# Attention on eight cores: exponentials four steps behind the maxima, without zero products at the turn

## The edit

`LEAD` goes from 3 to 4, so step i works on exponentials i - 12 instead of i - 11, and the loop (`LAST`) has one step more. The side work stays at its step numbers. At the first step of each unit's exponentials TensorE no longer runs four zero products ahead of the wait for `max_set`. Zero products at the start, at `j == 0` and at the end stay.

```diff
 STEPS = NP * 8
-LEAD = 3
+LEAD = 4
 FIRST_E = 8 + LEAD
 LAST = STEPS + FIRST_E
...
 WARM_UP = 16
-TURN_FILL = 4
 END_FILLERS = 24
...
                         if 0 <= j < STEPS:
                             b = next_bank()
                             if first and g == 0:
-                                for _ in range(TURN_FILL):
-                                    zero_product(b)
                                 pe.wait_ge(max_set, 8 * (j // 8 + 1))
                             exp_fill(j, g, 0, b)
```

## The computation

```python
attn = jnp.einsum('bhqd,bhkd->bhqk', query, key) / scale
attn = jax.nn.softmax(attn, axis=-1)
out = jnp.einsum('bhqk,bhkd->bhqd', attn, value)
x = _layernorm(x + out @ Wo_w + Wo_b)
x = _layernorm(x + mx_fp6(x) @ mx_fp6(weight).T + bias)
```

## The kernel as it stood

| what | value |
|---|---|
| time, median of 3 | 146.51 us (145.99 to 146.95) |
| profiled execution, its own time | 145.71 us |
| its span, slowest core (core 5) | 143.9 us |
| spans of the eight cores | 142.7 to 143.9 us |
| TensorE matmul busy | 123.1 us (85%) |
| VectorE busy | 104.8 us (73%) |
| ScalarE busy | 89.7 us (62%) |
| GpSimd busy | 37.3 us (26%) |
| `pmax` reductions, VectorE, x64 | 75.6 us, 1216 ns each |
| exponentials, ScalarE, x128 | 68.4 us, 605 ns each |
| zero products, TensorE, x73 | 19.1 us, 404 ns each |

### Profiler output for the unedited kernel

The page is one execution under the profiler, slowest core; times in us unless marked ns, Lnnn a source line. Parts: engine busy times, 40 slices in busy tenths (PEclk is TensorE's granted clock), DMA queues, the critical chain, the costliest instruction groups (busy, mean ns, idle before and its releaser), DMA issues.

```text
span 143.9 us, 3139 instructions; the slowest of 8 cores (142.7 to 143.9 us)
## 1 busy us (share of the span) xinstructions
PE 123.1 (85%) x1178; PEld 50.4 (35%) x1178; DVE 104.8 (73%) x191; ACT 89.7 (62%) x174; POOL 37.3 (26%) x121
## 2 busy tenths in 40 slices
PE   7968687899999999989799899899899989998040
PEld 2544233364535332333233233234233323363020
DVE  3146456797688669588989989988976886079953
ACT  4035567646793988599399499499499498700010
POOL 7200000060024006187862502502701721102000
PEclk9999999999999999999999999999999999999955
DMA  4983332247998300000002300000000000000001
GB/s 118 136 285 120 83 108 80 83 132 155 128 138 91 126 5 2 0 5 2 0 7 52 101 14 0 0 0 5 2 0 5 0 0 5 0 0 0 2 0 36
DMA packets 4244, 7.28 MB, mean 51 GB/s; under 512 B 722, under 2 KB 2914, under 8 KB 4134
## 3 DMA queue, kind: packets, MB, share of 16 engines
q1 hardware_dynamic: 4230, 7.09, 22.8%
HBM read 5.65 MB, written 1.43 MB: 49 GB/s over the span
## 4 chain that ended last, share of the span: by engine, by line
PE 45%; DVE 19%; ACT 17%; POOL 6%; issue 5%; DMA 5%; SPq 0%; POOLq 0%; DVEq 0%; ACTq 0%
ACT probs L729 11%; PE ps L573 10%; DVE pmax L810 9%; PE ps L556 7%; PE ps L525 6%; DMA x_sb<-xT 5%; PE ps L373 5%; PE ps L417 4%; PE ps L469 3%; ACT k_bf L694 3%; PE ps L476 2%; ACT KS L698 1%; POOL QS L1034 1%; ACT outT L734 1%; PE ps L389 1%
## 5 line engine op out<-in xcount | busy, mean ns | idle before, releaser
L810 DVE TENSOR_REDUCE pmax<-ps 128x2 f32<-128x1024 f32 x64 | 75.6, 1216 | 17.5 <-PE ps L525 17.5
L729 ACT ACTIVATE probs<-ps 128x512 f32<-128x512 f32 x128 | 68.4, 605 | 15.8 <-PE ps L556 15.4
L573 PE MATMUL ps<-probs,VS 128*9 128x256 f32 x512 | 39.5, 381 | 2.9 <-ACT outT L734 2.6
L525 PE MATMUL ps<-KS,QS 51*128 51x512 bf16 x128 | 35.2, 383 | 3.3 <-DVE pmax L810 2.3
L556 PE MATMUL ps<-QS,KS 51*128 51x256 bf16 x256 | 36.9, 273 | 0.4 <-POOL QS L1034 0.4
L556 PEld LDWEIGHTS ps<-QS,KS 51*128 51x128 bf16 x256 | 13.7, 94 | 30.7 <-issue 15.4
L373 PE MATMUL ps<-warm 128*128 128x512 bf16 x73 | 19.1, 404 | 1.0 <-DVE warm L777 1.0
L1020 POOL TENSOR_TENSOR mparts<-negm,zeros 128x4 bf16<-128x4 f32 x8 | 1.7, 213 | 66.5 <-DVE negm L817 66.5
L1034 POOL COPY QS<-mrows 3x64 bf16<-3x64 bf16 x64 | 14.8, 232 | 6.5 <-DVE mrows L824 3.3
L525 PEld LDWEIGHTS ps<-KS,QS 51*128 51x128 bf16 x128 | 10.3, 93 | 10.5 <-DVE pmax L810 4.7
L573 PEld LDWEIGHTS ps<-probs,VS 128*9 128x9 f32 x512 | 7.9, 88 | 17.0 <-ACT probs L729 10.4
(11 more groups left out here) (125 smaller groups left out, 93.3 us busy)
## 6 DMA issues: line engine op xcount, KB each, us to landing
k_parts<-k_bf SPq DMA_DIRECT2D x8, 120.0 KB
late_sb<-w_late SPq DMA_DIRECT2D x1, 579.5 KB, 11.4
KS<-k_parts SPq DMA_DIRECT2D x6, 96.0 KB
KS<-k_parts SPq DMA_DIRECT2D x2, 288.0 KB
x_sb<-xT SPq DMA_DIRECT2D x2, 256.0 KB, 7.2
x_sb<-xT SPq DMA_DIRECT2D x1, 512.0 KB, 9.5
tab_sb<-tables SPq DMA_DIRECT2D x1, 512.0 KB, 13.0
KS<-k_parts SPq DMA_DIRECT2D x2, 192.0 KB
```

The costliest lines, as they stand in the source:

```text
L525: return pe.matmul(bank(R0 + 2 * (t % 2) + g), QS[rows, unit, qt * P:(qt + 1) * P], KS[rows, unit, kc * CH:(kc + 1) * CH], start=True, sto ...
L573: mm = pe.matmul(ps[tile * QUAD:tile * QUAD + VW, PVB, 0:SQ], VS[:, 2 * pairs + half, 2 * unit + g, :], probs[:, j % PROBS, g, half * SQ:( ...
L729: act.activation(probs[:, j % PROBS, g, :], bank(b), ACT.Exp, scale=INV_TEMP).then_inc(ring_read, 1)
L810: dve.tensor_reduce(pmax[:, unit % 2, 2 * qt:2 * qt + 2, kc], ps[:, b:b + 2, :], AX.X, ALU.max).then_inc(r_used, 1)
```

## Timing with the edit

The edit saved 5.8% of the run time.

The changed kernel is faster: ratio 0.9415 (95% interval 0.9348 to 0.9483) to the kernel before, whose median beside it was 146.25 us, so about 137.7 us and 8.6 us less. Two of its four executions were disturbed (140.13 and 146.69 us, and the median with them is 139.03 us), so the ratio rests on the other two, 137.94 and 137.63 us.

What follows compares the result with a forecast made beforehand. VectorE's 0.88 us of idle time was taken to bound the saving per turn. Seven turns at 0.87 us took 6.1 us off 146.5, giving 140.4; an allowance for VectorE collisions made it 140.9 us, range 139.0 to 143.6.

Steps and rivals of the forecast that it cites:

- Step one, the turn: First step of a new unit's exponentials: 2.17 us falls to about 1.3, saving 0.87 us at seven turns, 6.1 us.
- ceiling: VectorE after a turn: its idle time of 0.65 and 0.23 us, 0.88 in all, allows that saving and no more.
- The first turns: Turns where side work loads TensorE: dropping 1.04 us of zero products pays by itself; counted at 0.87 us each.
- Step two, collisions on VectorE: VectorE, now the limit: collisions there take some of the gain, moving the forecast from 140.4 to 140.9 us.
- Step three, nothing gained or lost at the end: Last negated maximum to last unit's first exponential product: 4.4 us, just filled by four old steps plus paired sums.
- The strongest way to the other side, a falling clock: TensorE idles at turns, clock halves, 1.1 us step doubles at eight turns: about 149.2 us; slower by over 1%, chance 0.05.

## Looking back

### Why the prediction was right in direction and too small

Three words first. The lead is the number of steps that the exponentials stand behind the maxima, beyond the eight of their own unit; a turn is the first step of a new unit's exponentials; a period is the time from one unit's negated maximum to the next one's, and there are seven.

**The main cause.** The change is worth its 8.6 us only as a pair. Before, a new unit's exponentials waited for its maxima: GpSimd's copies of them ended 4.1 us after the unit's last maximum (77.25 to 81.38 us on core 5), and with a lead of three TensorE had nothing left to do in the last 0.9 us of the wait. Four zero products filled it, nearly for free; the exponential products followed at 81.53, 0.15 us behind the copies:

```profile
77.25 0.17 DVE L817 TENSOR_REDUCE negm<-pmax 128x4 f32<-128x16 f32 x1
...
79.14 2.24 POOL L1034 COPY QS<-mrows 3x64 bf16<-3x64 bf16 x8 [0.41 <-DVE mrows L824]
...
81.53 0.40 PE L556 MATMUL ps<-QS,KS 51*128 51x256 bf16 x4
```

A fourth step of lead fills the wait with real work, and then zero products would stand in the way. Measured, as ratios to the kernel before: the lead alone 0.996, the dropped zero products alone 1.005, both together 0.9415. With a lead of four, dropping them takes 1.07 to 1.09 us off six of the seven periods (7.0 us in the seven).

**Step one, the turn: right mechanism, wrong size. This is the step that failed.** The prediction gave each of seven turns 0.87 us, 2.17 us less a turn step of 1.3, in all 6.1 us, and took VectorE's idle time of 0.65 + 0.23 us as a ceiling at the same value. The seven periods gave 1.41, 1.48, 1.23, 0.92, 1.07, 1.03 and 1.07 us, together 8.2. Three things were mis-sized.

- The turn step takes 1.13 us, not 1.3: without a wait it is no longer than an ordinary step. The rows before the change held this already: 2.17 us less 1.04 us of zero products is 1.13.
- The ceiling is higher than the idle time shows. Before, the seven reductions between two transposes stood as 3.45 + 2.36 + 2.36 = 8.17 us with 0.88 us of gaps; without gaps they take 7.97 us. The last reduction before a gap adds about 1.23 us to its block, one with another right behind it about 1.12. So closing the gaps was worth 0.88 + 0.20 = 1.08 us, and 1.07 was measured in the periods of units 4-5 and 6-7.
- The first turns gave more. There TensorE is loaded with side work, and the removed 1.04 us pays in full (1.07 to 1.09 us a period); the prediction said that dropping them pays by itself there, but priced it at 0.87 all the same. The rest, 0.32, 0.40 and 0.16 us, comes from the lead: the kernel with a lead of four and the zero products kept shows it in the same periods. In the first period an exponential step is only put off to the end; this is read from the loop, and no run isolates it.

The fourth period gave only 0.92 us. GpSimd is still at the rotation there, and VectorE waits 0.73 us for it before the transpose instead of 0.21 us in the next period; 9.76 us and these 0.52 us are the 10.28 us measured.

**Step two, collisions on VectorE: a deduction that was not needed.** The prediction took 0.5 us off the gain for them. VectorE did become the limit, at 9.76 us a period, and with a lead of five that period stays at 9.76 us and the kernel takes 138.7 us. But the sum of terms had already been capped by VectorE, so the deduction counted the same limit twice.

**Step three, nothing gained or lost at the end: nearly right.** From the last negated maximum to the first exponential product of the last unit it was 4.48 instead of 4.39 us, and the time from that maximum to the end of the span grew from about 33.7 to 34.05 us, 0.3 us. The traces thus give 8.2 - 0.3 = 7.9 us, inside the interval of the measured gain (7.6 to 9.5 us). The 0.7 us between that and the measured 8.6 stay unexplained.

**The strongest way to the other side, a falling clock: it did not happen here, but it is real.** The prediction feared that without the zero products TensorE idles at the turns and its clock halves. With a lead of four it waits 0.47 us ahead of an ordinary turn and 0.99 us at one, and the cores that I read keep a granted clock of 1.00 through the attention stage. With the zero products dropped and the lead left at three, TensorE idled 0.84 and 0.89 us around one turn, and on five of eight cores the clock fell to 0.50 (1.2 GHz) for about 3 us, 1.1 us a time; that kernel saved 1.95 us on cores that kept the clock and was no faster in time. By the Trainium skill, TensorE: Matmul & The Clock Gate, Part 1: The HAM clock gate, "the default state is throttled, and activity releases the throttle". The traces agree in part: 0.50 came soon after idle time and 1.00 came back while TensorE worked, but three of the eight cores kept 1.00 through the same idle time. The price in the prediction, one doubled step of 1.1 us a drop, was right for the drops in that kernel; that all eight turns would have one was not.

**What the side work adds.** It stayed at its loop steps, so it moved one step against the exponentials. With side work and sums moved along, the kernel took about 141.3 us: GpSimd's rotation then delayed the maxima of one unit, TensorE idled 1.97 us instead of 0.99, and on three of eight cores the clock fell, which cost 1.1 to 2.4 us there (13.69 us instead of 11.25 for that period on the worst). So some 1 us on cores with a full clock, and 3.6 us in time, hang on that place, which the prediction did not price. How the 3.6 us divide over both causes on the slowest core was not isolated.

### What to carry to other kernels

A filler in a wait and the work that could replace it are one decision: price the four combinations, since either half alone may be worth nothing. When an engine feeds another through two buffers, look at where its spare time lies: here it came before the turn, did not pay for work after it, and the filler cost its full length once the wait was gone. And before taking a filler out, look at how long TensorE will idle in its place, on eight cores: the slowest one sets the time, and in the kernel with the wait left open it was one whose clock fell.

### What the runs showed of the hardware that was not expected

- The same idle time lowers the clock on some cores and not on others: after 1.97 and 1.96 us of idle time core 6 fell to 0.50 and core 0 stayed at 1.00, in one execution of one program. Gaps of 0.84 and 0.89 us, with two matmuls between, came before a drop on five of eight cores, and gaps of 0.49 and 0.89 us before one on four.
- Reductions of 128x1024 from PSUM cost 1.14 us each in a row of seven (7.97 us), and 0.1 us more for each place where the engine then waits, so removing a wait of VectorE gives back 0.1 us more than the wait.
- In the profiled execution of the changed kernel TensorE of core 1 stood still for 1.88 us in the middle of a product with V, between two weight loads, with the clock at 1.00. The period of units 2-3 was 12.89 us there and 10.95 us on cores 0, 2, 4, 6 and 7. The profile puts the matmul's wait down to ScalarE, which had been idle for 0.9 us when it ended, and the weight load's to nothing. Core 3 stopped there too (0.41 us), and so did cores 1 and 3 (0.91 and 1.33 us) of the kernel with the side work moved, each time after TensorE's 329th weight load. Each of these four stops ended 2.5 to 2.8 us after the start of a 16 KB transfer on the queue that the profile calls `q8 instruction`, which started at 47.5 to 49.4 us; on the other twelve cores of the two executions it started at 41.9 to 47.1 us, and none stopped there for more than 0.21 us. This points to TensorE waiting for its instructions, which no run isolates; why the transfer came late on those cores stays open.
